# Causal attention: the product of probabilities and values issued one unit later

**Profile.** The page is one execution under the profiler, slowest core; times in us unless marked ns, Lnnn a source line. Parts: engine busy times, 40 slices in busy tenths (PEclk is TensorE's granted clock), DMA queues, the critical chain, the costliest instruction groups (busy, mean ns, idle before and its releaser), DMA issues. The chain is left out here.

```text
span 2854.1 us, 72487 instructions
## 1 busy us (share of the span) xinstructions
PE 2587.1 (91%) x24589; PEld 1620.6 (57%) x24589; DVE 2173.1 (76%) x4500; ACT 2070.1 (73%) x4983; POOL 1513.2 (53%) x2353
## 2 busy tenths in 40 slices
PE   5889888866787799999999999999999999999994
PEld 2333333322232476777777777777777777777762
DVE  3778777547999687778778777888888778778764
ACT  1466666756663587888888888888888888888871
POOL 0000000006776676667666666776676667666650
PEclk7799999978889899999999999999999999999997
DMA  4000002004443221122212222222222221222110
GB/s 149 1 14 22 19 14 68 1 0 127 127 128 106 81 57 49 51 80 54 57 48 70 57 56 55 73 60 56 55 58 71 57 55 50 72 56 55 49 43 19
DMA packets 174574, 165.61 MB, mean 58 GB/s; under 512 B 41654, under 2 KB 148980, under 8 KB 174084
## 3 DMA queue, kind: packets, MB, share of 16 engines
q1 hardware_dynamic: 174212, 160.98, 20.2%
HBM read 63.02 MB, written 8.65 MB: 25 GB/s over the span
## 5 line engine op out<-in xcount | busy, mean ns | idle before, releaser
L1984 ACT ACTIVATE lo_PR<-ps,lo_NB,lo_A 128x96 f32<-128x96 f32 x1536 | 535.8, 434 | 7.2 <-POOL lo_NB L1762 1.8
L1751 POOL TENSOR_TENSOR lo_TB<-lo_TB,lo_RB 128x512 f32<-128x512 f32 x384 | 488.7, 1273 | 2.2 <-DVE lo_TB L2114 2.2
L616 DVE TENSOR_REDUCE ac_PM<-ps 128x1 f32<-128x512 f32 (+3 forms) x640 | 351.4, 604 | 128.1 <-PE ps L474 70.4
L1839 PE MATMUL ps<-lo_W,lo_XS 128*128 128x512 f32 x768 | 396.3, 598 | 18.2 <-DMA lo_W<-in_L_ffn_Wqkv 12.2
L597 ACT ACTIVATE ac_PT<-ps 128x1024 f32<-128x1024 f32 (+1 forms) x320 | 275.4, 896 | 147.0 <-PE ps L501 85.4
L1762 POOL TENSOR_TENSOR lo_NB<-lo_NM,lo_A 128x4 f32<-128x4 f32 x384 | 77.4, 202 | 518.7 <-DVE lo_NM L2126 518.7
L2120 DVE TENSOR_REDUCE lo_SS<-lo_SQ 128x8 f32<-128x512 f32 x384 | 262.4, 683 | 93.7 <-ACT lo_SQ L1997 92.9
L2002 ACT ACTIVATE lo_PTS<-ps 96x512 f32<-96x512 f32 x384 | 226.6, 590 | 140.4 <-PE ps L1852 137.4
L1766 POOL TENSOR_TENSOR lo_PR<-lo_PR,lo_RI 128x384 f32<-128x384 f32 x384 | 317.3, 826 | 2.1 <-DVE lo_RI L2091 2.1
L1845 PEld LDWEIGHTS ps<-ident,lo_TB 128*128 128x128 f32 x1536 | 192.8, 142 | 193.0 <-issue 171.2
L1884 PE MATMUL ps<-lo_W,lo_XS 128*128 128x256 f32 x768 | 269.0, 432 | 0.0
(11 more groups left out here) (244 smaller groups left out, 5643.7 us busy)
## 6 DMA issues: line engine op xcount, KB each, us to landing
lo_VB<-lo_VT SPq DMA_DIRECT2D x384, 96.0 KB, 2.2
sm_BS<-b_rows SPq DMA_DIRECT2D x128, 256.0 KB, 3.2
lo_VA<-lo_VT SPq DMA_DIRECT2D x384, 64.0 KB, 1.9
lo_VA<-lo_VT SPq DMA_DIRECT2D x384, 32.0 KB, 1.8
lo_XS<-xa SPq DMA_DIRECT2D x192, 32.0 KB, 1.9
lo_W<-in_L_ffn_Wqkv SPq DMA_DIRECT2D x24, 256.0 KB, 2.9
lo_XS<-xb SPq DMA_DIRECT2D x48, 128.0 KB, 2.3
ac_QS<-q_stack SPq DMA_DIRECT2D x16, 224.0 KB
```

What stands on the lines that cost most here:

```text
L616: dve.tensor_reduce(PM[:, st % 2, j, i, h:h + 1], bank("p1", k)[:, 0:w], AX.X, ALU.max, negate=True).then_inc(s.p1_maxed, 1)
L1751: pool.tensor_tensor(tb, tb, rb, ALU.add).then_inc(s.rotated, 1)
L1839: pe.matmul(c.ps[:, QK_B[par], :], XS[:, j % 2, :], W[:, g, 0:2 * GD], start=True, stop=True).then_inc(s.qk_done, 1)
L1984: m = act.activation(PR[:, par, h, :], s_bank[:, h % 2, (h // 2) * SPAN:(h // 2 + 1) * SPAN], ACT.Exp, scale=A[:, g, h:h + 1], bias=NB[:, ...
```

**Old kernel.**

- median of three runs: 2862.91 us
- the profiled execution, its own time: 2855.89 us
- its span: 2854.1 us
- TensorE matmul (PE) busy: 2587.1 us, 91%
- TensorE weight load (PEld) busy: 1620.6 us, 57%
- VectorE (DVE) busy: 2173.1 us, 76%
- ScalarE (ACT) busy: 2070.1 us, 73%
- GpSimd (POOL) busy: 1513.2 us, 53%

**Reference program.**

```python
c_kv = x @ W_DKV
k = (c_kv @ W_UK).reshape(b, t, h, hd); v = (c_kv @ W_UV).reshape(b, t, h, hd)
q = (x @ W_UQ).reshape(b, t, h, hd)
scores = jnp.einsum('bqhd,bkhd->bhqk', q, k) * scale
scores = jnp.where(causal, scores, -inf)
probs = jax.nn.softmax(scores, axis=-1)
ctx = jnp.einsum('bhqk,bkhd->bqhd', probs, v).reshape(b, t, d)
return ctx @ W_O
```

**Modification.** The product of two units n-2 and n-1, issued in the even iteration n, becomes that of n-3 and n-2, issued in the odd iteration n. The copy of the finished context moves from the first to the second unit of the next step, its turning from the third to the fourth, and GpSimd's copy of the next pair's values behind one more step of maxima. Instructions and their sizes stay the same; the rotation of the three banks follows the new place of the turning.

```diff
-CONTEXT_AT = [FIRST_UNIT[st + 1] + 2 for st in range(len(ALL_STEPS))]
+CONTEXT_AT = [FIRST_UNIT[st + 1] + 3 for st in range(len(ALL_STEPS))]
...
                 maxima(st)
-                if st % CHUNKS == 1 and st // CHUNKS + 1 < PAIRS:
+                if st % CHUNKS == 2 and st // CHUNKS + 1 < PAIRS:
                     values(st // CHUNKS + 1)
...
                 if n in CONTEXT_AT:
                     turn_context(CONTEXT_AT.index(n))
-                if n >= 2 and n % 2 == 0:
-                    before = STEP_OF[n - 2]
-                    attend(before, n - 2 - FIRST_UNIT[before])
+                if n >= 3 and n % 2 == 1:
+                    before = STEP_OF[n - 3]
+                    attend(before, n - 3 - FIRST_UNIT[before])
                 if n in TURN_AT:
                     maxima(TURN_AT.index(n))
...
-                if j == 0 and st >= 1:
+                if j == 1 and st >= 1:
                     leave(st - 1)
```

**Outcome.** Change in run time: -0.37%.

The changed kernel took 2847.26 us (median of seven runs, 2845.36 to 2856.45), the kernel before 2862.38 us in the runs beside it (2854.11 to 2863.82). The ratio on record is 0.9963, with an interval of 0.995 to 0.9977: faster, by 0.37%, or 10.6 us. The medians lie 15.1 us apart, a ratio of 0.9947, just outside that interval, so the size of the gain is known only to some microseconds. The profiled execution of the changed kernel took 2846.88 us, that of the kernel before 2855.89.

A forecast was written before the change was run, and what follows sets the result against it. No engine was taken as full; TensorE had the most work, and waits in its program-order queue delayed everything behind. Of 44.8 us waiting, 0.54 or 24 us saved: 2863 - 24 = 2839 us, range 2815 to 2862.

The forecast's parts named there:

- what the change removes: Causal attention, TensorE's queue: the product of n-2 and n-1 waits for unit n-1's exponential, 44.8 us; the change removes this wait.
- the size of the wait: Products of line 528 waiting on ScalarE in the attention: weight loads 33.4 plus matmuls 11.4, taken as 44.8 us.
- the share: Part of the products' wait expected back, a little over half: 44.8 x 0.54 = 24 us; other waits remain.
- copy and turning of the context keep their cost, one unit later: Context hand-off in the attention: its copy and turning were to cost as before, one unit later; no separate size given.
- VectorE takes back some of it: Attention: a TensorE that arrives earlier meets VectorE, with 351.4 us of reductions, more often; no size for the loss.
- The feared loss: Step ends, late hand-off: 32 steps each lose a 1.03 us product, 33 us, 2885 us; slower by over 0.5%: 0.08.

**Why the prediction was right about the direction and wrong about the size.**

The forecast was 2839 us, 24 us faster, with a range of 2815 to 2862; 2847.26 us came, in the range, and the ratio puts the gain at 10.6 us, less than half of 24. The forecast gave 0.64 to a gain of over 0.5%; the ratio makes it 0.37%, to which it gave 0.28.

- **Right: what the change removes.** The product of the newest pair of units waited for an exponential that was still running, with TensorE's queue standing behind it. One unit later this wait is gone: the array's idle time ahead of the products fell from 17.9 us to 0.0. That this is the source of the gain was shown by halving the exponentials with the order left as it was: the idle time fell to 4.7 us and the kernel took 2844.99 us, 20.9 us less than the kernel before beside it, and the new order then added little (2846.36 us; 1 to 4 us faster where the clocks were alike).
- **Wrong: the size of the wait, the step that failed.** The forecast added two rows, 33.4 us for weight loads and 11.4 us for matmuls of the product, to 44.8 us, and took 54% of it as what would be saved. Both rows see the same waits, and the weight loads' row also counts time in which the array still works on earlier matmuls: after the change the same weight loads still idle 24.3 us, with no releaser to name, while the array idles 0.0. The matmuls' row is the one to go by, 11.4 us up to 530 us and 17.9 us in the whole attention. Of these 17.9 us, 7.1 came back as idle time ahead of the context's turning, the maxima's transposes and the search, which leaves 10.8.
- **Right by luck: the share.** The 54% had no row behind it. Of 17.9 us it would have given 9.7, near the 10.6 measured; the miss lies in the 44.8 it was taken of. That 10.8 and 10.6 agree so closely is in part luck too: at like clocks the change is worth 14 us, and the idle rows do not tell why it is more.
- **Held, as far as the runs show: "copy and turning of the context keep their cost, one unit later".** In the kernel before, the turning (1.09 us) and a step's first product (1.04 us) stand in one unit, and in one step ScalarE waits 1.60 us for scores behind them; in the whole change they stand together again one unit later (1.06 and 1.05 us), and it waits 2.12; the step took 10.36 and 10.42 us. What the forecast did not see is that leaving copy and turning at their old place parts the two: ScalarE then waits 0.29 us, the step takes 9.66, and the kernel took 2846.43 us where the whole change took 2854.2 on the same chip. At like clocks this is worth 20 us instead of 14, though the array's idle rows are nearly the same in both (the 7.1 us came back there too). That the parting is the reason is argued, not shown: the bank rotation and GpSimd's copy of the values were put back with it.
- **Not foreseen: the clock.** After the attention's first 12 units the two traces of the changed kernel show the lower grant (1.2 GHz) for 31 and 27 us, that of the product moved alone for 55, that of the kernel before for 14. On the chip where both ran most often the median clock of the runs was 0.948 against 0.953; at 2.03 us of the time per 0.001 of clock, the slope of a straight line through 39 runs, this is 10 us of the 14, and only 5.1 us were left between the medians (2859.3 and 2854.2). In the runs of the result the medians lay 15.1 us apart; the clock of the kernel before is on record there for one run only (0.955, at 2855.89 us; the changed kernel's median is 0.951), so how much of the gain the clock took in them stays open. Whether the later product itself draws the lower clock is not settled either: with the search's reductions halved the clocks of the two orders were alike (0.953 to 0.956 and 0.954 to 0.955).
- **Partly right: VectorE takes back some of it.** With the reductions of the search halved, the old order idled 28.5 us at the products instead of 17.9, and the change was worth 22.0 us instead of some 14 at like clocks. So VectorE's pace hides about 10 us of the wait and holds back some 8 us of the gain. The forecast named this and put no number to it. Even with half the reductions the wait was 28.5 us, not 44.8.
- **The feared loss did not come as told.** Products ahead of the turned maxima or the context's copy were to cost up to 33 us. The idle time ahead of the maxima's transposes rose by 2.7 us, that ahead of the turning by 2.9.

The main cause, then: the change is faster because TensorE's array no longer stands idle 17.9 us at the products, of which 7.1 us come back elsewhere. It gained less than forecast because the forecast put this wait at 44.8 us, by adding two rows that show the same waits. A lower clock took up to 10 us, by estimate, in the runs where both clocks are on record.

Of the clock the Trainium skill, page "TensorE: Matmul & The Clock Gate", section "Terms", says that the penalty is about the time at the lower grant times its missing share, half of it here. The step in which the clock fell agrees roughly: it spent about 6.6 us at the lower grant (0.31 of 10.60 us missing, at half rate), which by this would cost 3.3 us, and it took 10.60 us where a like step at the full clock took 7.80, 2.8 us more.

**What to carry to other kernels.**

A wait on TensorE can appear twice in a profile, at the weight load and at the matmul (55.1 and 17.9 us here); only the matmul's idle time is time of the array, so read a gain from that row, as a first estimate (17.9 us; 14 and 20 were measured at like clocks), and do not add the two. When an instruction is moved in a queue, look at what it stands next to, before and after: here moving the product alone beat moving it together with its hand-off by 6 us at like clocks, probably because it parts two long pieces of TensorE's work that stood in one unit in the kernel before and again in the whole change. Where the runs of a kernel differ in mean granted clock, compare at like clocks before a difference of half a per cent is explained.

**What the runs showed that was not expected.**

- Halving the columns that VectorE reads in the search took 39 us off (2826.69 us against 2865.91 us beside it), of which some 10 us, by estimate, go with a higher clock (0.955 against 0.950), though VectorE had been busy only 76% of the span; in a full-pace step of the changed kernel's attention it is busy 86%.
- 0.001 of mean granted clock went with 2.03 us of these kernels' time (39 runs), and runs of the changed kernel on one chip ranged from 0.942 to 0.952 (2867.64 to 2847.76 us).
- With the product moved alone, ScalarE waited 18.7 us ahead of the context's copy, seven times as long as before (2.7 us), and the kernel was still the fastest of the three on its chip at like clocks (2843.0 us at 0.951, against 2849.2 and 2863.4).
